# Feed-forward stage unrolled, attention output kept by token tile, output bias added beside attention, down products two chunks behind

## What was changed

In attention, each head's output is written to its 16 columns of a token tile of `O2`, so that a group of tokens stands there as `phase_f` needs it; the gather and `ot` are gone and TensorE turns `O2` directly. The projection weights and the output bias are loaded at the start of attention, and GpSimd adds the bias to all of `X` after it has converted the feed-forward weights, within the first head. In `phase_f` the loops over groups are unrolled; `xh` and `yo` have two buffers, `hf` and `hp` three; the down products stand two chunks behind the up products, the next group's output is turned after up(0), projected after up(1), and its normed input turned after down(2), before up(5). ScalarE and VectorE take the next group's steps in a new order, and VectorE puts one hidden product between the statistics and the reciprocal root. In the diff, lines taken out of `phase_f`'s engine programs are left out; they stand in the listing above.

```diff
             load_max(0, 0)
             for i, (src, k) in enumerate(((W["fgT"], KC), (W["fuT"], KC), (W["fdT"], HC))):
                 sp.dma_start(wi[:, i].rearrange("p (k n) -> p k n", k=k), src.rearrange("(k p) n -> p k n", p=P)).then_inc(wi_loaded, 16)
+            sp.dma_start(T["ow"][:], W["owT"].rearrange("(k p) n -> p k n", p=P)).then_inc(wi_loaded, 16)
+            sp.dma_start(T["obias"][:], W["out_b"].to_broadcast([P, D])).then_inc(wi_loaded, 16)
...
                 x = psM[TURN_AT % MB][:].rearrange("p (c j e) -> p j c e", c=NQC, e=32)
                 ch.link(v.reciprocal(rden[:], x[:, :, :, d]))
-                o = O2[:, bass.ds(n, 1)].rearrange("p a (j c) e -> p (a j) c e", j=NQC)
+                o = O2[:, :, bass.ds(n * d, d)].rearrange("p (j c) e -> p j c e", j=NQC)
                 v.tensor_tensor(o, x[:, :, :, 0:d], rden[:].unsqueeze(3).to_broadcast([P, NQC, NQC, d]), ALU.mult).then_inc(normed, 1)
                 dve.wait_ge(normed, n + 1)
...
-                pool.wait_ge(wi_loaded, 48)
+                pool.wait_ge(wi_loaded, 80)
                 for i, w in enumerate((T["wg"], T["wu"], T["wd"])):
                     g_.tensor_copy(w[:].rearrange("p k n -> p (k n)"), wi[:, i])
+
+            def add_bias():
+
+                X = T["X"]
+                for g in range(NG):
+                    xs = X[:, g * GT:(g + 1) * GT]
+                    g_.tensor_tensor(xs, xs, T["obias"][:].unsqueeze(1).to_broadcast([P, GT, D]), ALU.add)
...
                     convert_weights()
+                    add_bias()
...
+LAG = 2
...
-        ow = sb("ow", [P, KC, D]); obias = sb("obias", [P, D])
-        ot = sb("ot", [P, GT, D]); otT = sb("otT", [P, KC, GTOK]); xn = sb("xn", [P, GT, D])
-        xh = sb("xh", [P, 2, KC, GTOK], F32R)
+        otT = sb("otT", [P, KC, GTOK]); xn = sb("xn", [P, GT, D])
+        xh = [sb(f"xh{i}", [P, 2, KC, GTOK], F32R) for i in range(2)]
         rs = sb("rs", [P, GT]); nm = sb("nm", [P, GT])
-        sg = sb("sg", [P, 2, GTOK]); hf = sb("hf", [P, 2, GTOK]); hp = sb("hp", [P, 2, 2, GTOK], F32R)
-        yo = sb("yo", [P, GT, D])
+        sg = sb("sg", [P, 2, GTOK]); hf = sb("hf", [P, LAG + 1, GTOK]); hp = sb("hp", [P, LAG + 1, 2, GTOK], F32R)
+        yo = [sb(f"yo{i}", [P, GT, D]) for i in range(2)]
         psT = ps("psT", [P, KC, GTOK]); psY = ps("psY", [P, GT, D])
         psP = psT[:].rearrange("p k (j c) -> p (k j) c", c=D)
-        w_loaded = sem("w_loaded"); chain = sem("chain")
-        gathered = sem("gathered"); turned_o = sem("turned_o"); kept_o = sem("kept_o"); biased = sem("biased"); projected = sem("projected")
+        chain = sem("chain")
+        turned_o = sem("turned_o"); kept_o = sem("kept_o"); projected = sem("projected")
-        down_done = sem("down_done"); y_done = sem("y_done"); stored = sem("stored")
+        down_done = sem("down_done"); y_done = sem("y_done"); stored = [sem(f"stored{i}") for i in range(2)]
...
+        RH = LAG + 1
         @block.sync
         def _(sp):
...
+            for g in range(NG):
+                sp.wait_ge(y_done, g + 1)
+                sp.dma_start(out[g * GTOK:(g + 1) * GTOK].rearrange("(j p) c -> p j c", p=P), yo[g % 2][:]).then_inc(stored[g % 2], 16)
+            for i in range(2):
+                sp.wait_ge(stored[i], NG // 2 * 16)
         @block.scalar
         def _(act):
             a = nc.scalar
...
             def keep(g):
                 act.wait_ge(turned_o, g + 1)
                 a.activation(otT[:], psT[:], ACT.Copy).then_inc(kept_o, 1)
             def norm(g):
                 act.wait_ge(stats, g + 1)
                 for j in range(GT):
...
+                    last = a.activation(xn[:, j], X[:, g * GT + j], ACT.Identity, bias=nm[:, j:j + 1], scale=rs[:, j:j + 1])
                 last.then_inc(normed, 1)
             def round_high(g):
                 act.wait_ge(turned, g + 1)
...
+                a.activation(xh[g % 2][:, 0], psT[:], ACT.Copy).then_inc(high, 1)
+            def gate(s):
+                act.wait_ge(g_done, s + 1)
+                a.activation(sg[:, s % 2], psG[s % 2][:], ACT.Silu, scale=FSCALE).then_inc(silu_done, 1)
+            def hidden_high(s):
+                act.wait_ge(h_done, s + 1)
+                if s >= RH:
+                    act.wait_ge(down_done, s - RH + 1)
+                a.activation(hp[:, s % RH, 0], hf[:, s % RH], ACT.Copy).then_inc(hh_done, 1)
+            keep(0)
+            norm(0)
+            round_high(0)
+            for g in range(NG):
+                more = g + 1 < NG
                 for m in range(HC):
...
+                    s = g * HC + m
+                    if more and m == HC - 1:
+                        round_high(g + 1)
+                    gate(s)
+                    if more and m == 3:
+                        norm(g + 1)
+                    hidden_high(s)
+                    if more and m == 0:
+                        keep(g + 1)
         @block.vector
         def _(dve):
             v = nc.vector
             ch = Chain(dve, chain)
...
             def residual(g):
...
+                xs = X[:, g * GT:(g + 1) * GT]
                 dve.wait_ge(projected, g + 1)
                 ch.link(v.tensor_tensor(xs, xs, psP, ALU.add))
                 for j in range(GT):
...
+                    last = v.bn_stats(st[:, j], X[:, g * GT + j])
+                ch.link(last)
                 for j in range(GT):
                     last = v.bn_aggr(mv[:, j], st[:, j])
                 ch.link(last)
+            def scales(g):
                 rstd(v, ch, mv[:], ve[:], ti[:], tj[:], tt[:], rs[:], nm[:]).then_inc(stats, 1)
             def round_low(g):
                 dve.wait_ge(high, g + 1)
...
+                v.tensor_tensor(xh[g % 2][:, 1], psT[:], xh[g % 2][:, 0], ALU.subtract).then_inc(low, 1)
+            def hidden(s):
+                dve.wait_ge(silu_done, s + 1)
+                if s >= RH:
+                    dve.wait_ge(hh_done, s - RH + 1)
+                v.tensor_tensor(hf[:, s % RH], psU[s % 2][:], sg[:, s % 2], ALU.mult).then_inc(h_done, 1)
+            def hidden_low(s):
+                dve.wait_ge(hh_done, s + 1)
+                v.tensor_tensor(hp[:, s % RH, 1], hf[:, s % RH], hp[:, s % RH, 0], ALU.subtract).then_inc(hl_done, 1)
+            residual(0)
+            scales(0)
+            round_low(0)
+            for g in range(NG):
+                more = g + 1 < NG
                 for m in range(HC):
...
+                    s = g * HC + m
+                    if more and m == 2:
+                        residual(g + 1)
+                    if more and m == HC - 1:
+                        round_low(g + 1)
+                    hidden(s)
+                    if more and m == 2:
+                        scales(g + 1)
+                    hidden_low(s)
+                dve.wait_ge(down_done, HC * (g + 1))
+                if g >= 2:
+                    dve.wait_ge(stored[g % 2], g // 2 * 16)
+                v.scalar_tensor_tensor(yo[g % 2][:].rearrange("p t c -> p (t c)"), psY[:].rearrange("p t c -> p (t c)"), FSCALE * FSCALE,
+                                       X[:, g * GT:(g + 1) * GT].rearrange("p t c -> p (t c)"), ALU.mult, ALU.add).then_inc(y_done, 1)
         @block.tensor
         def _(pe):
             t = nc.tensor
...
+            def turn_output(g):
+                b, i = g // (NG // B), g % (NG // B)
                 for k in range(KC):
                     for j in range(GT):
...
+                        last = t.transpose(psT[:, k, j * P:(j + 1) * P], O2[:, i * GT + j, b * D + k * P:b * D + (k + 1) * P], ident[:])
+                last.then_inc(turned_o, 1)
             def project(g):
                 pe.wait_ge(kept_o, g + 1)
             def turn_normed(g):
                 pe.wait_ge(normed, g + 1)
...
+                for k in range(KC):
                     for j in range(GT):
+                        last = t.transpose(psT[:, k, j * P:(j + 1) * P], xn[:, j, k * P:(k + 1) * P], ident[:])
+                last.then_inc(turned, 1)
+            def up(g, m):
+                s = g * HC + m
+                if s >= 2:
+                    pe.wait_ge(h_done, s - 1)
+                for w, o in ((wg, psG[s % 2]), (wu, psU[s % 2])):
+                    n = 0
+                    for k in range(KC):
                         for part in range(2):
...
+                            last = t.matmul(o[:], w[:, k, m * P:(m + 1) * P], xh[g % 2][:, part, k], start=(n == 0), stop=(n == 2 * KC - 1))
+                            n += 1
+                last.then_inc(g_done, 1)
+            def down(g, m):
+                s = g * HC + m
+                pe.wait_ge(hl_done, s + 1)
+                if m == 0 and g >= 1:
+                    pe.wait_ge(y_done, g)
+                for j in range(GT):
+                    for part in range(2):
+                        last = t.matmul(psY[:, j], hp[:, s % RH, part, j * P:(j + 1) * P], wd[:, m],
```

(79 more changed lines are left out.)

## The program it belongs to

```python
# x has been through the first attention and the first feed-forward block
h = _layernorm(x)                                    # feeds the second attention
att = softmax(einsum('bhte,bhse->bhts', xw, x_h) / sqrt(16))
o = einsum('bhts,bhsd->bhtd', att, vx).transpose(0, 2, 1, 3).reshape(b, t, 256)
x = x + o @ out_w.T + out_b                          # project + output bias + residual
h = _layernorm(x)
gate = h @ (w_gate / 127).T ; up = h @ (w_up / 127).T      # 256 -> 768
x = x + (silu(gate) * up) @ (w_down / 127).T               # 768 -> 256
```

## The kernel as it stood

| what | value |
| --- | --- |
| median of three runs | 2828.24 us |
| the profiled execution's own time | 2826.24 us |
| its span | 2824.5 us |
| TensorE busy, share of the span | 2464.3 us, 87% |
| VectorE busy | 2026.3 us, 72% |
| ScalarE busy | 1441.3 us, 51% |
| GpSimd busy | 336.9 us, 12% |
| stretch 2420 to 2480 us (attention): TensorE / VectorE / ScalarE busy of 60 us | 60.00 / 55.17 / 41.89 us, granted clock 1.00 |
| stretch 2560 to 2600 us (start of the last stage): of 40 us | 23.61 / 16.81 / 9.93 us, granted clock 0.68 |
| stretch 2640 to 2680 us (inside the last stage): of 40 us | 31.73 / 20.97 / 16.96 us, granted clock 0.96 |

### Profiler output for the unedited kernel

How to read it: one execution, slowest core, us unless ns; L and a number is a source line. 1 busy time by engine, 2 the same in 40 slices (tenths; PEclk the granted TensorE clock), 3 DMA queues, 4 the chain that set the end, 5 groups by cost and what they waited for, 6 DMA issues and landing times. The chain is left out here.

```text
span 2824.5 us, 51090 instructions
## 1 busy us (share of the span) xinstructions
PE 2464.3 (87%) x17672; PEld 1155.9 (41%) x17672; DVE 2026.3 (72%) x3781; ACT 1441.3 (51%) x1821; POOL 336.9 (12%) x668
## 2 busy tenths in 40 slices
PE   4605578889999989999999999999999999996787
PEld 3504466656666632332333323323323233324676
DVE  6478323356556578998998989989989899943554
ACT  3501133443333315666666666666666666673433
POOL 2410024441222241000000000000000000002000
PEclk8755788889999978999999999999999999997999
DMA  4413654410211222010101010101010101000000
GB/s 125 110 48 73 149 164 134 131 31 0 75 38 57 67 90 64 16 31 17 31 16 32 16 32 16 31 17 31 16 32 16 32 16 31 16 5 6 23 15 23
DMA packets 127735, 132.59 MB, mean 47 GB/s; under 512 B 27632, under 2 KB 103792, under 8 KB 127344
## 3 DMA queue, kind: packets, MB, share of 16 engines
q1 hardware_dynamic: 127472, 129.17, 17.1%
HBM read 74.17 MB, written 46.14 MB: 43 GB/s over the span
## 5 line engine op out<-in xcount | busy, mean ns | idle before, releaser
L1568 ACT ACTIVATE e_Pt<-e_psS 128x1024 f32<-128x1024 f32 x1024 | 992.8, 1021 | 494.6 <-PE e_psS L1602 491.3
L1472 DVE TENSOR_REDUCE e_mx<-e_psM 128x1 f32<-128x512 f32 x1024 | 659.1, 687 | 59.4 <-PE e_psM L1593 55.9
L1472 DVE TENSOR_REDUCE mx<-e_psM 128x1 f32<-128x512 f32 x984 | 633.3, 687 | 78.0 <-PE e_psM L1593 74.7
L1613 PE MATMUL e_psO<-e_Pt,e_Vh 128*32 128x512 f32 x4096 | 549.0, 608 | 0.7 <-ACT e_Pt L1568 0.7
L1593 PE MATMUL e_psM<-e_XS,e_QS 96*128 96x512 bf16 x1536 | 532.9, 387 | 5.8 <-DVE e_mx L1472 5.1
L1602 PE MATMUL e_psS<-e_QS,e_XS 128*128 128x512 bf16 x1536 | 458.6, 381 | 16.8 <-issue 14.5
L1593 PEld LDWEIGHTS e_psM<-e_XS,e_QS 96*128 96x128 bf16 x1536 | 148.4, 97 | 478.9 <-DVE e_mx L1472 227.1
L1602 PEld LDWEIGHTS e_psS<-e_QS,e_XS 128*128 128x128 bf16 x1536 | 147.5, 98 | 170.8 <-ACT e_Pt L1568 23.8
L1543 POOL TENSOR_TENSOR e_M<-e_mneg,e_one 128x16 bf16<-128x16 f32 x32 | 7.1, 221 | 1387.9 <-DVE e_mneg L1477 1387.8
L1613 PEld LDWEIGHTS e_psO<-e_Pt,e_Vh 128*32 128x32 f32 x4096 | 80.8, 108 | 215.8 <-issue 214.2
L1593 PE MATMUL e_psM<-XS,QS 96*128 96x512 bf16 x472 | 166.7, 393 | 2.0 <-PEq L943 2.0
(11 more groups left out here) (250 smaller groups left out, 2662.3 us busy)
## 6 DMA issues: line engine op xcount, KB each, us to landing
e_QS<-qp SPq DMA_DIRECT2D x144, 64.0 KB, 2.5
e_XS<-xp SPq DMA_DIRECT2D x144, 64.0 KB, 2.6
kv<-a_vs SPq DMA_DIRECT2D x8, 1024.0 KB, 5.6
d_kn<-kv SPq DMA_DIRECT2D x32, 256.0 KB, 3.0
d_kg<-kv SPq DMA_DIRECT2D x64, 128.0 KB, 2.8
d_tbd<-tn SPq DMA_DIRECT2D x128, 64.0 KB, 2.2
vx<-m_vst SPq DMA_DIRECT2D x8, 1024.0 KB, 6.3
e_Vh<-vx SPq DMA_DIRECT2D x32, 256.0 KB, 2.6
```

The costliest lines, as they stand in the source:

```text
L1472: v.reduce_max(mx[r % 2][:, t, q:q + 1], psM[place(t * NQC + q) % MB][:], AX.X).then_inc(max_used, 1)
L1568: a.activation(Pt[kt % 2][:, half * 2 * QC:(half + 1) * 2 * QC], psS[half][:].rearrange("p a c -> p (a c)"), ACT.Exp, scale=float(d) ** -0 ...
L1613: last = t_.matmul(psO[32 * j:32 * j + 32], Vh[r % 2][:, kt], Pt[kt % 2][:, j * QC:(j + 1) * QC], start=(kt == 0), stop=(kt == KT - 1))
```

## Forecast, written ahead of the run

The prediction took TensorE and the hand-offs it waits for to bound the last stage. Savings of 40 + 2 + 3.5 + 5.6 - 2, about 49 us, took 2828 to 2779 us; it predicted 2780 us, range 2768 to 2794.

## Timing with the edit

New time over old: 0.9829, so faster.

The changed kernel takes 2775.8 us (median of four runs, 2773.27 to 2782.33) against 2826.91 us before (four runs, 2821.4 to 2830.61): a ratio of 0.9829 with a 95% interval of 0.9813 to 0.9845, so 51 us less. The profiled execution took 2775.71 us, its span is 2773.8 us.

| stretch | before, us | after, us | difference |
| --- | --- | --- | --- |
| start to the last turn of attention (ahead of it only attention's output layout, GpSimd's adds and two loads are edited) | 2551.45 | 2547.87 | -3.6 |
| from there to the first turn of the last stage | 5.50 | 1.91 | -3.6 |
| first turn to first up product | 27.16 | 20.84 | -6.3 |
| first up product to that of the last group, seven steps | 215.36 | 180.74 | -34.6 |
| last group, up(0) to the output sum | 20.31 | 17.84 | -2.5 |

What follows compares the result with a forecast made beforehand.

Steps and rivals of the forecast that it cites:

- What bounds the stage: Last stage: TensorE and the hand-offs it waits for set the time; its own work is 22.1 of 30.8 us a group.
- With downs two behind, most waits vanish: Group steps of the last stage: down products two chunks behind remove most TensorE waits, 7 x 5.8 = 40 us less.
- The size of a step, 25.0 us: Last stage: one group takes 25.0 us instead of 30.8, TensorE's 22.1 us of work plus the waits that stay.
- The two waits that were to stay: In each group: projection waits about 0.4 us for the kept output, the last down about 2.5 us for its chain.
- the half-speed stretches: In each old group step, the missing 3 us are stretches at half the clock after the longest waits.
- The last group, 2 us less waiting: Last group of the last stage: it loses some 2 us of waits.
- The start: Last stage's start: 3.5 us less first-turn wait for gather and loads, 5.6 us less chain without GpSimd's bias adds.
- What was set against it, 2 us: Costs allowed: 1 us for bias adds in attention's first head, where VectorE is nearly full, 1 for fetching unrolled code.
- The forecast's way to end slower: Unrolled instructions arrive late on all engines, costing each group over 7 us; kernel takes 2835 us; slower by over 0.3%: chance 0.02.
- the forecast saving of 49 us: Whole kernel: 40 + 2 + 3.5 + 5.6 - 2, about 49 us less, from 2828 to 2779 us.

## Looking back

### Why the prediction was right, and where its steps missed

The prediction was 2780 us in a range of 2768 to 2794; 2775.8 us were measured. **The main cause of the outcome is that TensorE no longer waits in the middle of each group: seven group steps take 180.7 us instead of 215.4, and its wait before down products in the stage is 13.9 us instead of 46.5.** Another 10 us come from the stage's start. Point by point:

- *What bounds the stage.* It was said that TensorE sets the time together with the hand-offs it waits for, and that its own work is 22.1 us of a 30.8 us step. With the last down product of each group put behind the next group's first up product no down product of the steps waited, and a step took 22.5 us. That holds, with 0.4 us more work than was said.
- *"With downs two behind, most waits vanish", 40 us.* The seven steps gave 34.6 us. The mechanism is right, but this step of the forecast credits it with the whole gain, and that is wrong: the lag is worth less than half of it. With downs two behind as the only change to the old kernel it gained 14.8 us (ratio 0.9941, interval 0.9921 to 0.9961); taken out of the changed kernel it cost 15.5 us. In the old kernel with that lag the wait before downs fell from 46.5 to 14.2 us, but TensorE met new waits: 7.8 us for ScalarE's gather, 7.1 us for hidden products behind VectorE's statistics. By the profiles a step goes from 30.8 us to 28.5 with the lag, to 27.0 with the gather gone (beside that, two buffers and unrolling, neither of which was tried in that kernel), and to 25.8 with the next group's steps in their new places. In the seven steps that is 16, 10 and 8 us. With only those places put back the median was 2781.54 us beside 2775.8, a difference that the two intervals do not tell from zero; the longer step is what the trace shows. That the gather is worth 10 us follows from a difference of two such kernels and was not tried alone; the waits for it came to 7.8 us.
- *The size of a step, 25.0 us.* This is the term that was mis-sized: it is 25.8. The two waits that were to stay did, at 0.3 and 1.9 us (0.4 and 2.5 had been said), and at full clock a step is 24.9 us, close to the 25.0 in part by luck: the waits were 0.7 us shorter than said and TensorE's own work longer (busy 22.6 us of such a step, 22.1 said). But the sum had the half-speed stretches end with the long waits. They did not: behind every second of the waits of 1.9 us the next products ran at the lower of the clock's two levels, 1.2 GHz (an up product half in 1.60 to 1.72 us instead of 0.93), and those steps are 26.4 us. Counted over the seven steps against 24.9 us each it is 6.4 us, of which 1.9 lie in the first step, which starts at the lower level. When the last down was put behind the next group's first up product, the wait and the low clock left together and the kernel took 2751.9 us. The Trainium skill, "TensorE: Matmul & The Clock Gate", section "Loop structure matters more than you think", says that whether matmuls keep the higher clock is settled by the order of the loops. The runs agree: with the same work and one product placed later the granted clock went from 0.97 to 1.00 in this stretch.
- *The last group, 2 us less waiting.* From its first up product to the output sum it took 2.5 us less (20.3 and 17.8 us).
- *The start.* 3.5 us were forecast to go from the wait of the first turn, for the gather and the stage's loads, and 3.6 went; how much of it is the gather's and how much the loads' was not tried. 5.6 us were forecast for GpSimd's adds beside the statistics: with the adds alone put back the kernel took 5.4 us more (2781.24 us), the path from the first turn to the first up product grew by 5.7 us (26.5 and 20.8), and four operations of 0.17 us took 2.25 us each. The path to the first up product shrank by 6.3 us in all, since the first turn also ran at the higher clock (1.11 us, it had been 1.94). The Trainium skill, "SBUF — State Buffer", section "Who interferes with whom", says that VectorE instructions with two SBUF inputs contend with GpSimd instructions that read SBUF, that those in a mode that takes both port pairs contend with GpSimd, and that `tensor_reduce` on this chip never does. The traces agree, but for one operation: two `tensor_scalar` and two two-input operations of 4 columns were held for about one GpSimd add each, another `tensor_scalar` just ahead of them was not (0.17 us, in the kernel before 1.56), and attention's reductions stayed at 0.69 us beside the same adds.
- *What was set against it, 2 us.* One us was allowed for the adds in attention and one for fetching unrolled code. Attention's length did not move (1490.7 and 1490.6 us), and the old kernel with its loops unrolled took 2825.15 us beside 2821.71 (ratio 1.0008, interval 0.9995 to 1.0022). The first term is zero; the second is not told from zero, as the interval reaches from 1 us less to 6 us more. The forecast's way to end slower, over 7 us a group for unrolled instructions that arrive late, did not come: the unrolled old kernel's steps took 30.5 us beside 30.8, the changed kernel's 25.8.
- *What no term names.* 3.6 us of the 50.7 fall before the last turn of attention. Nearly all of it (1060.7 to 1057.3 us) is there when attention splits its first maxima. In the eight profiled kernels, whose code up to there computes the same, that mark lies anywhere from 1056.2 to 1063.4 us, so it isn't shown to be the change's. It isn't excluded either: the three kernels with the old attention lie at 1060.4 to 1063.4 us and the five with the new at 1056.2 to 1060.1; the cause is open. That the forecast saving of 49 us came so near to the 50.7 us between the two traces is in part luck: the steps fell short by 5.4 us, and against that stand the two empty allowances (2 us), these 3.6 us, and 1.3 us more than forecast at the start and in the last group.

Not tried alone: the second buffer of the normed input and that of the output rows, the output kept by token tile without the gather, and the earlier loads.

### What to carry to other kernels

When one engine feeds others and takes their result back, count the chain behind the hand-off in units of its own work and put that much work between; then look for the next wait, since lifting one (a lag of two chunks, 15 us) uncovers others (a gather, a statistics block), which fall to better places for other groups' steps. At the seam of two groups the same holds: work of the next group in front of the last product of this one was worth 24 us (21 us of the last stage in the traces), more than any part of the change that was tried alone. And move adds of GpSimd away from chains of tiny VectorE operations, to a stretch where VectorE does plain reductions.

### What the hardware showed that was not expected

- The clock's lower level came behind waits of 1.9 us, and not behind each: in the changed kernel behind every second group's. With the next group's steps back in their old places it came behind a wait of 1.32 us, which three shorter ones preceded (0.8, 0.5 and 0.6 us), in three of seven groups. With the last down product placed later, so that no wait of TensorE was left in the steps, the granted clock was 1.00 for 138 us on end.
- A VectorE operation of 0.17 us takes 2.25 us beside GpSimd's adds, as long as one of them, and four in a row did: 9.0 us for 0.7 us of work; one just ahead of them, beside the same adds, took 0.17 us, where in the kernel before the same one took 1.56 us. Why it was spared is open. A reduction from PSUM beside the same adds is not slowed at all (29 reductions of 689 ns in 20 us, with the adds and without).
